# Expert rows loaded in quarters and transposed by VectorE instead of TensorE, with closing sums loaded in smaller pieces

**Profiler page.** How to read it: one execution, slowest core, us unless ns; L and a number is a source line. 1 busy time by engine, 2 the same in 40 slices (tenths; PEclk the granted TensorE clock), 3 DMA queues, 4 the chain that set the end, 5 groups by cost and what they waited for, 6 DMA issues and landing times.

```text
span 872.2 us, 16533 instructions
## 1 busy us (share of the span) xinstructions
PE 784.7 (90%) x5457; PEld 418.7 (48%) x5457; DVE 467.6 (54%) x1748; ACT 749.1 (86%) x1028; POOL 336.1 (39%) x403
## 2 busy tenths in 40 slices
PE   4399999999899998998899999998889899999993
PEld 3378888888422222222222212322212278888882
DVE  7875522478856575236555555334533566622455
ACT  3348888876799999999999999999999977888882
POOL 2767777756502120002100002100471354777543
PEclk9999999999999999999999999999999999999998
DMA  7723433312101000000000000014011022432543
GB/s 226 177 77 90 119 101 92 123 55 70 45 8 47 1 1 2 1 1 2 1 2 1 1 1 2 1 60 134 29 56 41 26 62 62 128 97 87 161 127 103
DMA packets 65099, 52.79 MB, mean 61 GB/s; under 512 B 7846, under 2 KB 58839, under 8 KB 65008
## 3 DMA queue, kind: packets, MB, share of 16 engines
q1 hardware_dynamic: 55920, 34.73, 14.6%
q0 software_dynamic: 9088, 16.94, 6.0%
HBM read 29.56 MB, written 23.90 MB: 61 GB/s over the span
## 4 chain that ended last, share of the span: by engine, by line
PE 43%; issue 25%; ACT 18%; DVE 7%; POOL 5%; DMA 2%; ACTq 0%; POOLq 0%; SPq 0%; DVEq 0%
ACT arena L1482 17%; PE psum L1569 13%; PE psum L1590 13%; PE psum L1703 5%; PE psum L1689 2%; PE psum L1662 2%; PE psum L1540 2%; POOL sorted_x L827 2%; PE psum L1550 2%; POOL chosen_y L835 1%; POOL sq L844 1%; PE psum L1657 1%; PE psum L1615 1%; PE psum L1626 1%; POOL qh L854 1%
## 5 line engine op out<-in xcount | busy, mean ns | idle before, releaser
L1482 ACT ACTIVATE arena<-psum 128x1024 f32<-128x1024 f32 x512 | 471.7, 1124 | 4.9 <-PE psum L1689 4.8
L1703 PE MATMUL psum<-arena,V 128*16 128x512 f32 x2048 | 270.2, 599 | 2.3 <-DVE oT L1129 1.9
L827 POOL DMA_INDIRECT sorted_x<-XN,dest x128 | 125.1, 977 | 145.8 <-DVE dest L996 108.6
L1453 ACT ACTIVATE arena<-psum,arena 128x256 f32<-128x256 f32 x312 | 138.1, 473 | 27.0 <-PE psum L1569 25.8
L1569 PE MATMUL psum<-arena 128*128 128x256 f32 x624 | 150.0, 384 | 0.1
L1590 PE MATMUL psum<-arena 128*128 128x256 f32 x624 | 148.0, 380 | 0.0
L1689 PE MATMUL psum<-weights 32*128 32x512 f16 x1024 | 101.3, 385 | 41.1 <-ACT arena L1482 36.0
L835 POOL DMA_INDIRECT chosen_y<-own,y_at x108 | 105.8, 980 | 57.9 <-DVE own L1094 31.1
L1569 PEld LDWEIGHTS psum<-arena 128*128 128x128 f32 x624 | 113.7, 192 | 14.6 <-issue 1.6
L1590 PEld LDWEIGHTS psum<-arena 128*128 128x128 f32 x624 | 113.0, 190 | 13.2
L1689 PEld LDWEIGHTS psum<-weights 32*128 32x128 f16 x1024 | 26.0, 91 | 181.9 <-ACT arena L1482 168.1
(11 more groups left out here) (179 smaller groups left out, 762.7 us busy)
## 6 DMA issues: line engine op xcount, KB each, us to landing
xs<-sorted_x SPq DMA_DIRECT2D x78, 130.0 KB
weights<-in_L_ffn_W_dram SPq DMA_DIRECT2D x2, 2048.0 KB, 9.3
weights<-in_L_ffn_W_dram SPq DMA_DIRECT2D x16, 256.0 KB, 6.6
weights<-chosen_y SPq DMA_DIRECT2D x4, 1024.0 KB, 5.4
sorted_x<-zeros SPq DMA_DIRECT2D x23, 130.0 KB, 3.3
X<-in_L_attn_x_dram SPq DMA_DIRECT2D x8, 256.0 KB, 5.2
sorted_x<-XN,dest POOLq DMA_INDIRECT x128, 2.4
weights<-chosen_y SPq DMA_DIRECT2D x1, 2048.0 KB, 8.5
```

The source lines that it names most:

```text
L827: pool.indirect_dma_start(xs_dram, bass.IndirectOffsetOnAxis(ap=dest[:, k, i:i + 1], axis=0), XN[:, i, :], None).then_inc(scattered[G.g], 16)
L1453: act.activation(hid[:, N % 2, c, :], bank[c][:, 0:ST], ACT.Relu, bias=wbuf[:, N % 2, B1_AT + c:B1_AT + c + 1]).then_inc(relu_done, 1)
L1482: act.activation(probs[:, u % PSLOTS, :], psum[:, at:at + 2, :].rearrange("p b n -> p (b n)"), ACT.Exp, scale=UNSCALE).then_inc(exp_done, 1)
L1703: mm = pe.matmul(bank[6][32 * j:32 * j + VW, :], V[:, b % 2, c, 4 * g + j, :], probs[:, u % PSLOTS, j % 2 * 512:(j % 2 + 1) * 512], start= ...
```

**Old kernel.**

- time, median of 3 runs: 872.63 us (872.24 to 873.62)
- profiled execution: its own time / span: 874.08 us / 872.2 us
- granted TensorE clock, mean: 0.993
- busy: TensorE / ScalarE / VectorE / GpSimd: 784.7 / 749.1 / 467.6 / 336.1 us
- first expert stage, about: 79 to 223 us
- attention, about: 223 to 701 us
- second expert stage, about: 701 to 859 us

**Computes.**

```python
def ffn(x, Wr, br, W1, b1, W2, b2):           # 8 experts, hidden width 512
    scores = einsum('bsd,de->bse', x, Wr) + br
    indicator = one_hot(top_k(scores, 2)).sum(-2)
    weights = softmax(where(indicator > 0, scores, -inf))
    for i in range(8):
        h = relu(einsum('bsd,dh->bsh', x * indicator[..., i:i+1], W1[i]) + b1[i])
        out += (einsum('bsh,hd->bsd', h, W2[i]) + b2[i]) * weights[..., i:i+1]

x = x + 0.5 * ffn(layernorm(x))
x = x + attention(layernorm(x))                # 16 heads of 8, RMS-normalised q and k
x = x + 0.5 * ffn(layernorm(x))
```

**Modification.** The rows of a tile are loaded by five transfers instead of one: four of 32 columns each, which lay the 256 rows out as 32 partitions x 8 blocks x 32 values, and one for the two tags. VectorE then transposes all 32x32 blocks in one instruction from SBUF to SBUF. TensorE's `turn`, its PSUM bank and the waits around it are gone. There are six row buffers instead of four, two of them in memory that attention uses in between, and three weight buffers instead of two. The chosen rows for the sums are fetched in pieces of four (or five) token tiles, most of them between the tiles' loads. The sends of one more tile of the first stage go behind the first stage. Some small steps of the attention's plan and of the start change their place.

```diff
-XSLOTS = 4
+XSLOTS = 6
+XOWN = 4
+XFIRST = 2
+Q = 32
+QUARTERS = D // Q
+LANDED = 16 * (QUARTERS + 1)
+WSLOTS = 3
...
-PARTS = ([range(BT * c, BT * (c + 1)) for c in range(BATCH)], [range(0, 16), range(16, 26), range(26, 30), range(30, 32)])
-LOAD_AT = ((25, None, None, None), (28, 35, None, None))
+STORES = [range(0, 16), range(16, 26), range(26, 30), range(30, 32)]
+PARTS = ([range(0, 4), range(4, 8)] + [range(BT * c, BT * (c + 1)) for c in range(1, BATCH)],
+         [range(t, t + 4) for t in range(0, 16, 4)] + [range(16, 21), range(21, 26)] + STORES[2:])
+LOAD_AT = ((25, 26, None, None, None), (28, 29, 30, 31, 35, 36, None, None))
...
-            items += [("split", 7, None), ("send", NST - 1, None), ("turn_qk", 6, 4), ("turn_qk", 7, 5)] + sum(add, []) + part[:1]
+            items += [("split", 7, None), ("send", NST - 2, None), ("send", NST - 1, None), ("turn_qk", 6, 4), ("turn_qk", 7, 5)] + sum(add, []) + part[:1]
...
+                    if f and n < XSLOTS and N % XSLOTS < XFIRST:
+                        sp.wait_ge(relu_done, HC * NST + 1)
                     at = sp.value_load(r_at[0:1, n:n + 1], min_val=0, max_val=ROWS - ST)
-                    sp.dma_start(xs[:, N % XSLOTS, :, :], part(xs_dram, at)).then_inc(xs_in[N % XSLOTS], 16)
+                    for a in range(QUARTERS):
+                        sp.dma_start(xs[N % XSLOTS][Q * a:Q * (a + 1), :, :],
+                                     xs_dram[bass.ds(at, ST), Q * a:Q * (a + 1)].rearrange("(b t) d -> t b d", t=Q))\
+                            .then_inc(xs_in[N % XSLOTS], 16)
+                    sp.dma_start(tags[:, N % XSLOTS, :, :],
+                                 xs_dram[bass.ds(at, ST), D:XD].rearrange("(j p) d -> p j d", p=P))\
+                        .then_inc(xs_in[N % XSLOTS], 16)
...
-                for n in range(sent, NST - 1):
+                for n in range(sent, NST - 2):
                     send(0, n)
...
                 def turned(n):
                     N = f * NST + n
-                    dve.wait_ge(xs_turned, N + 1)
+                    dve.wait_ge(xs_in[N % XSLOTS], LANDED * (N // XSLOTS + 1))
...
-                    dve.tensor_copy(xst[:, N % 2, :], bank[4][:, 0:ST]).then_inc(xst_full, 1)
+                    if N >= 2:
+                        dve.wait_ge(h_full, HC * (N - 1))
+                    if f and n == 0 and pl is FAST:
+                        dve.wait_ge(pv_done, BT * NB - 2)
+                    dve.transpose(xst[:, N % 2, :].rearrange("p (b t) -> p b t", t=Q), xs[N % XSLOTS])\
+                        .then_inc(xst_full, 1)
...
                 fetch(0)
+                if f == 0:
+                    fetch(1)
...
-                    if n + 1 < NST:
-                        fetch(n + 1)
+                    if f and n < 2:
+                        fetch(n + 1)
+                    if (f == 0 or n) and n + 2 < NST:
+                        fetch(n + 2)
...
-            def turn(f, n):
-                N = f * NST + n
-                pe.wait_ge(xs_in[N % XSLOTS], 16 * (N // XSLOTS + 1))
-                if N:
-                    pe.wait_ge(xst_full, N)
-                for j in range(SUB):
-                    mm = pe.transpose(bank[4][:, j * P:(j + 1) * P], xs[:, N % XSLOTS, j, 0:D], ident[:, :])
-                mm.then_inc(xs_turned, 1)
...
-                    if n + 1 < NST and (f, n + 1) not in LATER:
-                        turn(f, n + 1)
                     pe.wait_ge(xst_full, N + 1)
...
-                        pe.wait_ge(exp_done, 2 * BT * NB - 2)
-                        turn(1, 0)
                         values(K, BT - 1)
```

More of the change, by code:

```diff
@@ L299, in fast_plan @@
             if k == 3:
-                items += rsqrt_of(first, first + BT)
+                root = rsqrt_of(first, first + BT - 2)
+                items = items[:2] + root[:1] + turn_o + root[1:] + items[3:] + rsqrt_of(first + BT - 2, first + BT)
         elif prep:
@@ L355, in general_plan @@
         if b == 0:
-            items += [("send", NST - 1, None)] + combines(range(BT, TILES))
+            items += [("send", NST - 2, None), ("send", NST - 1, None)] + combines(range(BT, TILES))
         items += [("general", b, None)]
@@ L528, in build @@
         fill_at = sb("fill_at", [P, E], I32)
-        xs = sb("xs", [P, XSLOTS, SUB, XD])
+        xown = sb("xown", [P, XOWN, ST // Q, Q])
+        tags = sb("tags", [P, XSLOTS, SUB, XD - D])
         xst = carve([P, 2, ST])
-        wbuf = carve([P, 2, WSTEP])
+        wbuf = carve([P, WSLOTS, WSTEP])
         hid = carve([P, 2, HC, ST])
@@ L536, in build @@
         more = carve([P, (YSLOTS - YOWN) * SUB, D])
+        xmore = carve([P, XSLOTS - XOWN, ST]).rearrange("p s (b t) -> p s b t", t=Q)
+        xs = [xmore[:, k, :, :] if k < XFIRST else xown[:, k - XFIRST, :, :] for k in range(XSLOTS)]
         own = sb("own", [P, YOWN * SUB, D])
@@ L634, in build @@
         y_in = [[sem(f"y_in{f}{c}") for c in range(len(PARTS[f]))] for f in range(2)]
-        xs_turned = sem("xs_turned")
         xst_full = sem("xst_full")
@@ L718, in store @@
             def store(c):
-                at = slice(PARTS[1][c][0], PARTS[1][c][-1] + 1)
+                at = slice(STORES[c][0], STORES[c][-1] + 1)
                 sp.wait_ge(combined, TILES + at.stop)
@@ L745, in fetch @@
                         sp.wait_ge(y_out[k], 32 * outs(f, whole(f, tiles[-1]), k))
-                    if f == 0 and c >= 2:
-                        sp.wait_ge(combined, PARTS[f][c - 2][-1] + 1)
+                    if f == 0 and tiles[-1] >= 2 * BT:
+                        sp.wait_ge(combined, tiles[-1] - 2 * BT + 1)
                     at = tiles[0] % (2 * BT) if f == 0 else tiles[0]
@@ L775, in experts @@
                         fetch(c)
-                        if f and c == 3:
+                        if f and c == len(PARTS[f]) - 1:
                             store(1)
@@ L793, in _ @@
             store(3)
-            sp.wait_ge(out_done, 16 * len(PARTS[1]))
+            sp.wait_ge(out_done, 16 * len(STORES))
         @block.gpsimd
@@ L1082, in turned @@
                     N = f * NST + n
-                    dve.wait_ge(xs_turned, N + 1)
-                    dve.scalar_tensor_tensor(out=y_at[:, n, :], in0=xs[:, N % XSLOTS, :, D + 1],
-                                             scalar=code[:, n:n + 1], in1=xs[:, N % XSLOTS, :, D],
+                    dve.wait_ge(xs_in[N % XSLOTS], LANDED * (N // XSLOTS + 1))
+                    dve.scalar_tensor_tensor(out=y_at[:, n, :], in0=tags[:, N % XSLOTS, :, 1],
+                                             scalar=code[:, n:n + 1], in1=tags[:, N % XSLOTS, :, 0],
                                              op0=ALU.not_equal, op1=ALU.add)
-                    dve.tensor_copy(xst[:, N % 2, :], bank[4][:, 0:ST]).then_inc(xst_full, 1)
+                    if N >= 2:
[4 more added lines that the diff above has]
+                        .then_inc(xst_full, 1)
                 def rows(n):
@@ L1362, in constants, with projections @@
                 link(dve.tensor_scalar(g_scale[:, :], power[:, :], UNSCALE, None, ALU.mult))
+            def projections():
                 dve.wait_ge(w_turned, 1)
@@ L1413, in _ @@
             aside(ROUTES, ROUTES.blocks[6], link)
+            projections()
             dve.wait_ge(bias_t, 1)
@@ L1438, in fetch @@
                     at = act.value_load(w_at[0:1, n:n + 1], min_val=0, max_val=(E - 1) * WSTEP)
-                    if N >= 2:
-                        act.wait_ge(yt_full, N - 1)
-                    act.activation(wbuf[:, N % 2, 0:WUSED], weights[f][:, bass.ds(at, WUSED)], ACT.Copy)\
+                    if N >= WSLOTS:
+                        act.wait_ge(yt_full, N - WSLOTS + 1)
+                    act.activation(wbuf[:, N % WSLOTS, 0:WUSED], weights[f][:, bass.ds(at, WUSED)], ACT.Copy)\
                         .then_inc(w_full, 1)
@@ L1453, in experts @@
                         act.activation(hid[:, N % 2, c, :], bank[c][:, 0:ST], ACT.Relu,
-                                       bias=wbuf[:, N % 2, B1_AT + c:B1_AT + c + 1]).then_inc(relu_done, 1)
-                    if n + 1 < NST:
+                                       bias=wbuf[:, N % WSLOTS, B1_AT + c:B1_AT + c + 1]).then_inc(relu_done, 1)
+                    if f and n < 2:
                         fetch(n + 1)
+                    if (f == 0 or n) and n + 2 < NST:
+                        fetch(n + 2)
                     act.wait_ge(y_full, N + 1)
                     act.activation(yt[:, N % 2, :], bank[6][:, 0:ST], ACT.Identity,
-                                   bias=wbuf[:, N % 2, B2_AT:B2_AT + 1]).then_inc(yt_full, 1)
+                                   bias=wbuf[:, N % WSLOTS, B2_AT:B2_AT + 1]).then_inc(yt_full, 1)
                     if (f, n) in GATES:
@@ L1556, in experts @@
                 closing = pl.blocks[NB + 1] if f and pl is FAST else []
-                if not closing:
-                    turn(f, 0)
                 for n in range(NST):
```

(8 more changed lines are left out.)

**Predicted.** TensorE, never pausing in the two expert stages, was taken as the bound, 3.90 us a tile falling to 3.68. Gains of 8.4, 5.7 and 1.4 us sum to 15.5, or 857.1; plus 1 us gives 858 us, range 850 to 874.

**Effect.** Change in run time: +1.0%.

| | before | after |
|---|---|---|
| time, median of 5 runs each | 872.63 us (871.58 to 873.62) | 882.16 us (878.92 to 884.07) |
| ratio, 95% interval | 1 | 1.0104 (1.0088 to 1.0121) |
| span of the profiled execution | 872.2 us | 882.2 us |
| first expert stage: first layer-one matmul to first attention score | 58.61 to 222.23 = 163.6 us | 59.86 to 234.19 = 174.3 us |
| attention: to the first layer-one matmul behind it | 479.3 us | 475.4 us |

The first stage is counted here from its first layer-one matmul, which the timeline before has at 58.61 us and not at "about 79", as the table of the profile before says.

A forecast was written before the change was run, and what follows sets the result against it.

The forecast's parts named there:

- the price is in the transfers: Expert stages, DMA engines: 1,280 packets a tile instead of 256, at 36 ns each 2.9 us on 16 engines, below 3.68.
- late rows: Allowance of 1 us added to the forecast time for rows that arrive late.
- strongest case for a slower time: Expert-stage transfers: small packets cost 45 ns, 4.27 us a tile, 29 us lost, 901 us; slower overall was given 0.20.
- Six buffers hide the latency.: Tile row loads in the expert stages: six row buffers cover the transfers' latency; no time was charged for it.
- 0.42 was guessed from the copy: VectorE, each expert tile: the new SBUF transposition takes about as long as the removed copy out of PSUM, 0.42 us.
- the forecast sum: Gain over both expert stages together, 15.5 us, giving 857.1 us before the allowance of 1 us.
- 8.4 forecast: Second expert stage: 38 tiles each 0.22 us shorter, 8.4 us, all on the path that ends last.
- 7.1: First expert stage: 5.7 us from the first 26 tiles plus 1.4 us from the rest.
- half of the gain: End of first expert stage, GpSimd's sends 4.27 us apart on the chain: about half of 2.9 us counted, 1.4 us.

**Why the prediction was wrong.**

**The main cause.** 858 us was forecast, in a range of 850 to 874. The changed kernel took 882.2 us, against 872.6 before, because SyncE has to issue five transfers for a tile instead of one. Its program takes 3.18 us a tile instead of 1.29, against a tile of 3.67 us on TensorE. SyncE thus hardly gets ahead: in the tiles of both stages it waited 0.2 us for VectorE to free a row buffer, against 166.7 us before. Where it is little ahead, what it issues between the tiles makes TensorE wait: in the first stage eight blocks of zeros, about 1.2 us each in the queue, and in both stages the chosen rows for the sums, for which VectorE waited 8.8 and 8.4 us. In the second stage, where SyncE was four tiles ahead when the zeros began, they cost less than 1 us. With the four quarter loads made into one transfer of the same 1,024 small packets, the kernel took 856.8 us. With the load of the old kernel cut into five, and no other change, the old kernel took 885.5 us. With a sixth issue the new one took 909.4 us.

**What the loss consists of.** Against the kernel with one transfer the changed one loses 174.3 - 158.8 = 15.5 us in the first stage and 172.6 - 162.8 = 9.8 us in the second. With the chosen rows issued two or three tiles earlier, and still five issues, 8.0 of the first and all 9.8 of the second come back, and the kernel took 863.6 us, faster than before. The 7.5 us that stay in the first stage lie mainly where the zero blocks are issued. So about 18 us were chosen rows late in a slow queue, and 7 to 8 us rows late behind the zeros. The order of the loads, which counts in tiles, had its part: the chosen rows are fetched "at tile 25" before and after, but with six buffers instead of four that is behind the load of tile 30 and no longer behind that of tile 28, two slow loads further down the queue. So these 18 us need both, slow issues and a late place: fewer issues alone or an earlier place alone took them away.

**The step that failed: "the price is in the transfers".** The forecast charged the smaller packets to the DMA engines, at the mean of 36 ns a packet, found 2.9 us a tile and judged that to fit into the tile. It never charged what SyncE pays to issue them, though the timeline before had the issues as rows of their own, and for late rows it added 1 us. Late rows and late chosen rows cost 25.4 us, the distance between the changed kernel and the one with a single transfer for the quarters. The charge it made was too large: 84,944 more packets cost 48.3 us of each of 16 engines over the run, which is 9 ns for each packet more and 0.6 us more a tile, where 2.3 us more had been allowed. Its strongest case for a slower time, packets at 45 ns and 901 us, had the right sign with the wrong mechanism; with every small packet in place and fewer issues the kernel was 1.7% faster than before.

The Trainium skill ("Perfetto Trace Analysis", 'What "DMA-bound" means') lists among the limits of a DMA-bound kernel the DMA engines and, beside them, the sequencer of the issuing engine, whose track is then solid with DMA slices. The trace agrees in part: SyncE's program fills 3.18 us of a 3.67 us tile, but the issues themselves only 1.84 + 0.39 = 2.23 us of it. The Trainium skill ("DMA: Bandwidth & Descriptors", "Rules for kernel authors") also advises one transfer over all 128 partitions instead of two over halves of them. That agrees with the 13.6 us which the cut into five by partitions cost the old kernel, though the reason that the page gives, shared engines, isn't what this trace shows: there the hardware queue's share of the engines rose only from 14.6% to 16.1%.

**"Six buffers hide the latency."** The forecast relied on six row buffers to cover the time that a transfer needs. Buffers help where the queue runs ahead. At the zeros VectorE went on 2.4 us after the tags' transfer was issued, but the issue itself was late: SyncE regains only 3.67 - 3.18 = 0.5 us of lead a tile, and TensorE lost 7 to 8 us at the zeros of the first stage alone.

**The gain: right for a tile; the sum in part by luck.** TensorE's tile fell from 3.90 to 3.67 us, as forecast from the 0.22 us that its transposition took, and VectorE's transposition took 0.44 us where 0.42 was guessed from the copy. With the four quarters in one transfer the kernel was 15.1 us faster than before; the forecast sum was 15.5, or 14.5 with the 1 us for late rows. That they lie so close is in part luck, for the parts were mixed differently: second stage 170.7 - 162.8 = 7.9 us (8.4 forecast), first stage 163.6 - 158.8 = 4.8 (7.1), attention 479.3 - 475.4 = 3.9 (none). For the end of the first stage, where GpSimd is on the chain, the forecast counted half of the gain. GpSimd's sends there stayed 4.2 us apart, and of the last ten tiles six became 0.21 to 0.23 us shorter and the last four not at all, so a part of the gain was rightly left out.

Of the 3.9 us in attention, 1.75 are won in its first 20 us and 0.7 behind ScalarE's last exponential. These fit the two changes at its ends, one tile's sends out of the chain at the start and no row transposition before the last values. The other 1.5 us are won 186 and 304 us into it, where ScalarE had waited 0.77 and 0.24 us for scores and now doesn't; small steps of the attention's plan were moved as well. None of these changes was run alone, so the causes of this part aren't shown.

**The pieces.** Nothing was counted for fetching the chosen rows in smaller pieces. With large pieces the changed kernel took 888.7 us, so the small ones are worth about 6 us in this kernel, in which the chosen rows come late; in a kernel where they come in time that wasn't measured.

**What to carry to other kernels.**

A transfer has two prices, on the DMA engines and on the queue of the engine that issues it. Cutting one load into several raises the second price by about 0.5 us for each issue here, so add up the issuing engine's whole program per tile, with register loads and everything it issues between, and compare it with the bound engine's tile. Look also at how far ahead the queue is where a burst of other transfers stands: the same eight zero blocks cost 7 to 8 us with a lead of one tile and less than 1 us with a lead of four. When the number of buffers changes, look again at every place where a load stands in an order counted in tiles: the same number then means another place in the queue. And where a queue is near its limit, first move the loads whose lateness stops everything behind them, which cost one line here and gave back 18 of 25 us.

**What the runs showed of the hardware.**

- The length of an issue on SyncE's queue did not follow the bytes: in the kernel after, 0.32 us for a quarter of rows (32 KB in 256 packets), 0.39 us for the tags (2 KB in 256 packets) and 0.39 us for a piece of chosen rows (512 KB), as medians. Each added issue cost 0.47 to 0.50 us a tile (1.78 us with two, 3.18 with five, 3.68 with six). Not every issue was that short: single quarters took up to 1.98 us, and the sixteen weight loads of 256 KB between 0.37 and 4.7 us. The runs don't show why.
- Reading a row number into a register before a load is a part of its own: in the kernel before, the read took 0.27 us and the register instructions and the check behind it 0.17 (medians), in a tile in which 1.29 us between two issues hold one issue of 0.40.
- Each transfer of SyncE's that was added brought 16 packets of its own in these runs: 64 a tile with four more issues in the old kernel, 16 a tile with a sixth in the new one.
- A wait of TensorE cost more than its length, because the granted clock fell behind it. After 2.74 us of waiting the eight matmuls of layer one took 3.61 us instead of 1.89; the granted clock of that stretch (111 to 115 us) was 0.57 of full speed, in part at the lower of its levels, 1.2 instead of 2.4 GHz. After the long wait for chosen rows it was 0.56 (183 to 187 us):

```profile
...
111.00:115.00 4.00, 3.44 (x8) 0.57 0.30 93
...
183.00:187.00 4.00, 4.00 (x12) 0.56 0.53 80
...
```

  The columns are the stretch, its length, TensorE's busy time (instructions), the granted clock, and the DMA engines' share and GB/s.
- Packets of 128 and 8 bytes were cheap on the DMA engines: 9 ns for each packet more, where the mean packet of the kernel before had cost 36 ns. This is a difference between two kernels, in which 1,280 small packets took the place of 256 of 520 bytes, and not the price of a small packet by itself.
